# The last three units of a dilated-attention kernel swap their accumulator banks, one score correction moves ahead of a class attention, and one layer norm moves to ScalarE

## The chip, the cores and the metric

The kernel runs on one core of a Trainium2 chip. The metric is the device time of one execution in microseconds (us): 646.79 us is the median of three executions of the kernel before (646.58 to 646.85).

The engines are called as the profile calls them: PE is TensorE (PEld its weight loads), DVE is VectorE, ACT is ScalarE, POOL is GpSimd, and SP is the engine from whose queue nearly all DMAs are issued. Each engine works through its own queue in order, and engines wait for each other through semaphores.

## What is computed

The input is 8 sequences ("batches") of 512 tokens with 128 features. The reference, cut down:

```python
x = x + layernorm(attention(layernorm(x)))     # 16 heads of 64, masked scores, softmax, then w_o
x = x + layernorm(x @ (W + lilora).T + b)      # a small feed-forward layer ("ffn")
# attention mask: same segment of 64 tokens, or a distance of up to 256 that is a multiple of 4
```

## The kernel before

**Units.** The work is cut into 64 units: 8 batches of 8 head pairs. A unit's scores have two parts. The class part holds the keys that share a token's position modulo 4, the local part those of its own segment. Both lie in a PSUM tile `score` of 1536 columns (three banks of 512), of which there are two, for even and odd units. Two more PSUM tiles, `work[0]` and `work[1]`, have one bank each. These eight banks are all that there are.

**The life of a unit.** PE projects (`y`), then makes the scores. DVE turns them and takes the row maxima (`shift`). SP's DMA places the shift into a row of `y_lo`. PE then corrects the scores with it in two steps, `shift_class` (L552) and `shift_local` (L559). ACT takes the exponential (`p`, L945 or L1006) and its f16 upper half `p_hi` (L881, L882). POOL makes the lower half `p_lo` (L450). PE multiplies these with the input: `attend_class` for each of the two heads (L599) and `attend_local` in two turns (L616). ACT copies the result out (`z_sb`, L889 or L940). PE multiplies with the joined value and output weights (`output`, L625) and leaves for each head a bank `u`, whose column 0 holds the softmax denominators. For the even head DVE divides and adds it into `att` (`add_even`, L1041 to L1052). For the odd head ACT scales it (`scale_odd`, L874) and POOL adds it (`add_odd`, L444).

**The end of the program** is written out by hand behind the loop over units, and is where the change lies. Units 60 to 63 are called u60 to u63, batch 6 is b6 and the last batch is b7 (L337 to L344). In the loop every attention uses the `work` banks (`z_work`, `work_banks`). At the end `score[0]` is free after the exponential of u62, so its second and third bank are used too (`z_score`, `score_banks`), and its first bank takes the ffn of b6 (L807, L820). PE's order at the end is: the transposes of `hid` of b6 (L807), the attention of u61 with the two score corrections of u63 in it, the ffn matmuls of b6 (L820), the output of u61, the attention of u62, that of u63, the outputs of u62 and u63 (L625, L847).

The waits that the change touches are these two of PE, since u61's sums go to the banks in which u60's outputs lie:

```python
wait_step(pe, p_ready, u61, 1, 1)
wait_step(pe, added, u60, 1, 1)       # DVE has read work[0]
attend_class(u61, 0, 0)
wait_step(pe, u_scaled, u60, 1, 1)    # ACT has read work[1]
attend_local(u61, 0, 0)
```

**The chain behind it.** ACT's queue holds, in this order: the hid copy (L1001), `scale_odd` of u60, the two z copies of u61, the exponential of u63, its `p_hi`, `scale_odd` of u61, and the z copies of u62 and u63. POOL's holds `add_odd` of u60 and of u61, the joining of both accumulators of b7 (L525), the reciprocal root for the layer norm of b6's ffn (L435, L438) and that batch's last sum `x_out` (L528). DVE's holds the ffn of b6 with its bias (L1215), `add_even` of u61, `p_lo` of u63 (L1222, in two pieces, in POOL's stead), the statistics of the ffn (L1022, L1026), the normalising `f_ln` (`norm_apply`, L1032, four instructions), the additions of u62 (L1232, L1237) and of u63 (L1263, L1269), and then b7's two layer norms with its ffn in halves. The first `a_ln` of b7 (L1256) also waits for b6's `x_out`.

Of the kernel before, what the change touches and what calls it, by code (L numbers as in the profile page):

```python
# [31 lines left out]
DIL = 4  # L32
# [7 lines left out]
HG = 2  # L40
# [47 lines left out]
def wait_step(eng, sem, pos, each, more):  # L88

    wait(eng, sem, pos, each * PAIR, each * pos.s + more)  # L90
# [7 lines left out]
def dilated_attention_lora_block(nc, x, w_q, w_k, w_v, w_o, ffn_w, ffn_b, lora_down, lora_up, down_aux, up_aux, out):  # L98
# [14 lines left out]
    with ExitStack() as ctx:  # L113
# [227 lines left out]
        score_banks = [score[0][:, (1 + h) * 512:(2 + h) * 512] for h in range(HG)]  # L341
        u_banks = [[score[1][:, h * 512:h * 512 + 256] for h in range(HG)], [work[h][:, 0:256] for h in range(HG)]]
        turned_hid = [score[1][:, 1024:1280], score[0][:, 0:256]]
        ffn_banks = [score[0][:, 512:768], score[0][:, 1024:1280]]  # L344

# [190 lines left out]
        def _(pe):  # L536
# [48 lines left out]
            def shift_local(p):  # L585
                local_scores(p, xT_hi, y_lo, False, True).then_inc(shifted, 1)
# [222 lines left out]
            wait_step(pe, p_ready, u61, 1, 1)  # L809
            wait_step(pe, added, u60, 1, 1)  # L810
            attend_class(u61, 0, 0)
            wait_step(pe, u_scaled, u60, 1, 1)
            attend_local(u61, 0, 0)
            shift_class(u63)
            attend_local(u61, 1, 0)
            attend_class(u61, 1, 0)
            shift_local(u63)
            wait_batch(pe, hidT_ready, b6, 1, 1)
            for r in range(DIL):
                last = pe.matmul(score[0][:, r * P:(r + 1) * P], hidT[:, r, :], weffT[:], start=True, stop=True)  # L820
# [12 lines left out]
            wait_step(pe, added, u61, 1, 1)  # L833
            attend_class(u63, 0, 0)
            pe.wait_ge(p63_lo_ready, 2)
            wait_step(pe, u_scaled, u61, 1, 1)
            attend_local(u63, 0, 0)
            attend_local(u63, 1, 0)
            attend_class(u63, 1, 0)
            for h in range(HG):  # L840
                wait_step(pe, z_ready, u62, HG, h + 1)
                output(u62, h, score_banks)
            wait_step(pe, z_ready, u63, HG, HG)
# [20 lines left out]
        def _(act):  # L864
            def scale_odd(pv):

                u = work[1][:].rearrange("q (r d) -> q r d", r=DIL)
# [134 lines left out]
            scale_odd(u60)  # L1002
            copy_z(u61, work_banks)
# [14 lines left out]
        def _(dve):  # L1018
# [15 lines left out]

            def add_even(p):

                u = work[0][:].rearrange("q (r d) -> q r d", r=DIL)
                wait_step(dve, u_done, p, HG, 1)
# [4 lines left out]
                for r in range(DIL):  # L1043
                    if r == DIL - 1:

                        wait_step(dve, u_done, p, HG, HG)
                        wait_step(dve, u_scaled, p, 1, 0)
                        dve.reciprocal(rden[1][:], work[1][:].rearrange("q (r d) -> q r d", r=DIL)[:, :, 0]).then_inc(rden_ready, 1)  # L1048
                    if p.g == 0:
# [165 lines left out]
            dve.tensor_tensor(ffn[:], by_row(score[0][:, 0:512]), bias[:].unsqueeze(1).to_broadcast([P, DIL, D]), ALU.add).then_inc(ffn_ready, 1)  # L1215
            add_even(u61)

# [7 lines left out]
            norm_stats(DIL, ffn, t_stats[2], t_mv[2], stat_step[2], stats_ready[2], b6)  # L1225
            norm_apply(f_ln, ffn, 2, f_ln_ready, b6)

            dve.wait_ge(att_joined, 1)
            for h in range(HG):
                wait_step(dve, u_done, u62, HG, h + 1)  # L1230
                wait_step(dve, (added, u_scaled)[h], u61, 1, 1)
                dve.reciprocal(rden[h][:], by_row(score_banks[h])[:, :, 0]).then_inc(rden_ready, 1)  # L1232
                wait_step(dve, rden_ready, u62, HG, h + 1)
                if h:
                    dve.wait_ge(u62_added, 1)
                for r in range(DIL):
                    last = dve.scalar_tensor_tensor(a[:, r, :], by_row(score_banks[h])[:, r, :], rden[h][:, r:r + 1], a[:, r, :], ALU.mult, ALU.add)  # L1237
                last.then_inc(u62_added, 1)
# [79 lines left out]
```

## Time and profile before

| | us |
|---|---|
| median of three runs | 646.79 |
| the profiled execution, its own time | 647.44 |
| its span, first to last instruction | 645.7 |
| PE busy in the span | 595.6 |
| DVE busy | 538.5 |
| POOL busy | 494.2 |
| ACT busy | 487.9 |
| DVE busy in the last 20.7 us of the span | 15.05 |
| PE busy in the last 20.7 us of the span | 3.08 |

The times of the trace count from the first instruction. Busy shares say little here: the change touches the last three of 64 units and one layer norm, all of it behind 608 us, so the rows to read are those of the end, in order of time, engine by engine. In a timeline each row is a start, a duration, an engine, a line of the kernel, an operation with its output and inputs, and a count of merged instructions. What stands in brackets is the engine's idle time before it and what ended it. A merged row's duration runs from its first start to its last end.

### The profile page before, as it was taken

What the parts mean: (1) busy time and instruction counts of PE and PEld (TensorE: products, weight loads), DVE (VectorE), ACT (ScalarE), POOL (GpSimd) and SP (SyncE); (2) the same over time, 40 slices, a digit from 0 to 9 for tenths busy, and PEclk for the clock granted to TensorE, in tenths of its full rate; (3) what the DMA queues carried; (4) which work ended last, traced back from release to release, by engine and by line L of the source; (5) the groups of instructions that cost most, each with busy time, mean ns of one, the idle gap of its engine ahead of it and who ended that gap; (6) DMA issues with size and microseconds to landing.
All of it is one profiled execution on the core that took longest, in us unless ns stands there. A gap on an engine that the chain in (4) does not pass through costs nothing.

```text
span 645.7 us, 21735 instructions
## 1 busy us (share of the span) xinstructions
PE 595.6 (92%) x8694; PEld 450.5 (70%) x8694; DVE 538.5 (83%) x1612; ACT 487.9 (76%) x815; POOL 494.2 (77%) x296
## 2 busy tenths in 40 slices
PE   6588999999999999999999999999999999999871
PEld 5345777776777767776777767776777767777761
DVE  4366877889889988989889988999889988989676
ACT  1446888887788877887788877887888887888840
POOL 5325679787889778887889778887889787888832
PEclk9588999999999999999999999999999999999995
DMA  5000000000001100100001100100001100000000
GB/s 171 1 2 18 14 7 2 19 19 19 3 3 35 35 2 3 35 19 20 2 2 36 35 2 3 36 19 19 2 3 35 29 9 3 18 20 2 20 18 16
DMA packets 16392, 12.15 MB, mean 19 GB/s; under 512 B 4287, under 2 KB 13988, under 8 KB 16292
## 3 DMA queue, kind: packets, MB, share of 16 engines
q1 hardware_dynamic: 15824, 10.62, 5.6%
q8 instruction: 68, 1.11, 0.7%
q14 instruction: 32, 0.26, 0.1%
q10 hardware_dynamic: 468, 0.15, 0.1%
HBM read 6.44 MB, written 2.10 MB: 13 GB/s over the span
## 4 chain that ended last, share of the span: by engine, by line
PE 71%; DVE 11%; issue 8%; ACT 6%; POOL 2%; DMA 0%; ACTq 0%; DVEq 0%; POOLq 0%
PE work L625 16%; PE score L552 12%; PE work L599 10%; PE score L559 8%; PE work L616 7%; PE work L545 4%; PE score L569 4%; PE work L547 4%; PE work L546 3%; DVE blk_max L1065 2%; DVE turned L1060 2%; ACT y_sb L912 2%; DVE att L1052 1%; ACT p_hi L924 1%; PE work L679 1%
## 5 line engine op out<-in xcount | busy, mean ns | idle before, releaser
L450 POOL TENSOR_TENSOR p_lo<-p,p_hi 128x1536 f16<-128x1536 f32 x63 | 195.7, 3106 | 2.8 <-ACT p_hi L882 2.7
L464 POOL TENSOR_TENSOR y_lo<-y_sb,y_hi 128x1024 f16<-128x1024 f32 x64 | 136.6, 2134 | 71.9 <-ACT y_hi L922 71.9
L1060 DVE STREAM_TRANSPOSE turned<-score 128x1536 f32<-128x1536 f32 x64 | 112.9, 1765 | 22.9 <-PE score L559 22.9
L625 PE MATMUL work<-vo,z_sb 128*128 128x128 f32 x992 | 127.1, 281 | 2.8 <-ACT z_sb L940 2.8
L912 ACT ACTIVATE y_sb<-work 128x512 f32<-128x512 f32 x128 | 76.3, 596 | 69.7 <-PE work L547 66.9
L625 PEld LDWEIGHTS work<-vo,z_sb 128*128 128x128 f32 x992 | 115.4, 191 | 8.9 <-ACT z_sb L940 4.0
L1065 DVE TENSOR_REDUCE blk_max<-turned 128x48 f32<-128x1536 f32 x64 | 112.2, 1753 | 2.2
L945 ACT ACTIVATE p<-score,g_max 128x1536 f32<-128x1536 f32 x63 | 97.1, 1541 | 0.0
L874 ACT ACTIVATE u_sb<-work,rden 128x128 f32<-128x128 f32 x216 | 61.6, 368 | 33.8 <-DVE rden L1048 33.8
L444 POOL TENSOR_TENSOR att_odd<-att_odd,u_sb 128x512 f32<-128x512 f32 x54 | 72.8, 1348 | 8.2 <-ACT u_sb L874 8.2
L922 ACT ACTIVATE y_hi<-y_sb 128x1024 f16<-128x1024 f32 x64 | 67.7, 1057 | 2.0
L1052 DVE SCALAR_TENSOR_TENSOR att<-work,rden,att 128x128 f32<-128x128 f32 x216 | 64.2, 339 | 1.9
L940 ACT ACTIVATE z_sb<-work 128x512 f32<-128x512 f32 x122 | 65.1, 583 | 0.2 <-PE work L599 0.2
L924 ACT ACTIVATE p_hi<-p 128x1024 f16<-128x1024 f32 x62 | 64.6, 1041 | 0.0
L1073 DVE TENSOR_REDUCE quad_max<-blk_max 32x48 f32<-32x48 f32 x256 | 49.1, 192 | 8.1
L545 PE MATMUL work<-xC_hi,g_hi 128*128 128x512 f16 x128 | 50.3, 393 | 2.9 <-DVE g_lo L1198 2.9
L599 PE MATMUL work<-p_hi,xv_hi 128*128 128x128 f16 x504 | 49.3, 220 | 2.7 <-DVE att L1052 1.0
L547 PE MATMUL work<-xC_lo,g_hi 128*128 128x512 f16 x128 | 49.8, 389 | 0.0
L546 PE MATMUL work<-xC_hi,g_lo 128*128 128x512 f16 x128 | 49.7, 388 | 0.0
L599 PEld LDWEIGHTS work<-p_hi,xv_hi 128*128 128x128 f16 x504 | 32.5, 98 | 23.3 <-issue 9.0
L599 PE MATMUL work<-p_hi,xv_lo 128*128 128x128 f16 x504 | 48.7, 219 | 0.0
L599 PE MATMUL work<-p_lo,xv_hi 128*128 128x128 f16 x504 | 48.7, 219 | 0.0
(194 smaller groups left out, 1145.8 us busy)
## 6 DMA issues: line engine op xcount, KB each, us to landing
x_in<-_attn_hidden_states_dram SPq DMA_DIRECT2D x8, 256.0 KB, 3.1
xn<-xn SPq DMA_DIRECT2D x32, 64.0 KB, 2.2
x_res<-_attn_hidden_states_dram SPq DMA_DIRECT2D x8, 256.0 KB, 2.9
out_dram<-x_out SPq DMA_DIRECT2D x7, 256.0 KB, 2.5
y_lo<-shift SPq DMA_DIRECT2D x64, 2.0 KB, 1.7
wq_sb<-in_L_attn_w_q_dram SPq DMA_DIRECT2D x1, 512.0 KB, 4.1
wk_sb<-in_L_attn_w_k_dram SPq DMA_DIRECT2D x1, 512.0 KB, 6.2
wv_sb<-in_L_attn_w_v_dram SPq DMA_DIRECT2D x1, 512.0 KB, 7.2
```

Source lines behind the costliest of these rows:

```text
L444: pool.tensor_tensor(att_odd[p.par][:], att_odd[p.par][:], u_sb[p.s % 2][:], ALU.add).then_inc(added_odd, 1)
L450: pool.tensor_tensor(p_lo[p.s % 4][:], p32[p.s % 2][:], p_hi[p.s % 4][:], ALU.subtract).then_inc(p_ready, 1)
L464: pool.tensor_tensor(y_lo[p.s % 4][:].rearrange("d h g r i -> d (h g r i)"), y_sb[p.s % 2][:].rearrange("d h n -> d (h n)"), y_hi[p.s % 4] ...
L545: pe.matmul(work[h][:], g_hi[:, head, :], xh, start=True, stop=False)
L547: pe.matmul(work[h][:], g_hi[:, head, :], xl, start=False, stop=True).then_inc(y_done, 1)
L552: pe.matmul(half[:, :, r % 2, :], xC[p.par][:, r, :], y[p.s % 4][:, :, :, r, :].rearrange("d h g i -> d (h g) i"), start=False, stop=end a ...
L599: last = pe.matmul(z[h][:, r, :].rearrange("d (g i) -> d g i", i=SI), xv[p.par][:, r, :], pr[p.s % 4][:, col:col + 2 * P].rearrange("k (g ...
L625: last = pe.matmul(to[h][:, r * P:(r + 1) * P], z_sb[p.s % 2][h][:, r * P:(r + 1) * P], vo[:, h * PAIRS_W + p.g, :], start=True, stop=True)
L912: act.activation(y_sb[py.s % 2][:, h, :], work[h][:], ACT.Copy).then_inc(y_copied, 1)
L945: act.activation(p32[pm.s % 2][:], score[pm.s % 2][:], ACT.Exp, scale=exp_scale).then_inc(exp_ready, 1)
L1060: dve.transpose(turned[:], score[p.s % 2][:]).then_inc(turned_ready, 1)
L1065: dve.tensor_reduce(blk_max[:], turned[:].rearrange("q (b k) -> q b k", k=32), AX_X, ALU.max).then_inc(blk_max_ready, 1)
```

## The change

It does three things, all in the part written by hand.

1. **Banks.** u61's sums and outputs go to `score_banks`, u62's to `work_banks`, u63's to `score_banks`: each the other way round than before. So u61 no longer waits for u60's banks. u62 now carries the waits for u60 (`added`, `u_scaled`), and u63's waits for u61 stay, for other banks. The second half of u63's outputs goes to `score_banks` and the last ffn to the `work` banks.
2. **Order.** `shift_local` of u63 stands in front of `attend_class(u61, 1)` and no longer behind it.
3. **f_ln of b6** is applied by ACT, as `f_ln = ffn * rstd + off`, behind its last z copy. DVE makes only `off = -mean * rstd` (one instruction of 4 columns, `t_off`) where it had four instructions of 128 columns.

```diff
-        u_banks = [[score[1][:, h * 512:h * 512 + 256] for h in range(HG)], [work[h][:, 0:256] for h in range(HG)]]
+        u_banks = [[score[1][:, h * 512:h * 512 + 256] for h in range(HG)], [score[0][:, (1 + h) * 512:(1 + h) * 512 + 256] for h in range(HG)]]
-        ffn_banks = [score[0][:, 512:768], score[0][:, 1024:1280]]
+        ffn_banks = [work[0][:, 0:256], work[1][:, 0:256]]
...
             wait_step(pe, p_ready, u61, 1, 1)
-            wait_step(pe, added, u60, 1, 1)
-            attend_class(u61, 0, 0)
-            wait_step(pe, u_scaled, u60, 1, 1)
-            attend_local(u61, 0, 0)
+            attend_class(u61, 0, 0, z_score)
+            attend_local(u61, 0, 0, z_score)
             shift_class(u63)
-            attend_local(u61, 1, 0)
-            attend_class(u61, 1, 0)
+            attend_local(u61, 1, 0, z_score)
             shift_local(u63)
+            attend_class(u61, 1, 0, z_score)
...
-                output(u61, h)
+                output(u61, h, score_banks)
 
             wait_step(pe, p_ready, u62, 1, 1)
-            attend_class(u62, 0, 0, z_score)
-            attend_local(u62, 0, 0, z_score)
-            attend_local(u62, 1, 0, z_score)
-            attend_class(u62, 1, 0, z_score)
+            wait_step(pe, added, u60, 1, 1)
+            attend_class(u62, 0, 0)
+            wait_step(pe, u_scaled, u60, 1, 1)
+            attend_local(u62, 0, 0)
+            attend_local(u62, 1, 0)
+            attend_class(u62, 1, 0)
...
-            scale_odd(u61)
-            copy_z(u62, score_banks)
-            copy_z(u63, work_banks)
+            scale_odd(u61, score_banks[1])
+            copy_z(u62, work_banks)
+            copy_z(u63, score_banks)
+            act.wait_ge(off_ready, 2)
+            for r in range(DIL):
+                last = act.activation(f_ln[:, r, :], ffn[:, r, :], ACT.Identity, bias=t_off[:, r:r + 1], scale=t_rstd[2][:, r:r + 1])
+            last.then_inc(f_ln_ready, 1)
...
-            norm_apply(f_ln, ffn, 2, f_ln_ready, b6)
+            wait_batch(dve, rstd_ready[2], b6, 1, 1)
+            wait_batch(dve, hid_ready, b6, 1, 1)
+            dve.scalar_tensor_tensor(t_off[:], t_mv[2][:, :, 0], -1.0, t_rstd[2][:], ALU.mult, ALU.mult).then_inc(off_ready, 1)
```

The rest of the diff gives `scale_odd` and `add_even` the bank as an argument and names the new banks where outputs of u62 and u63 are made and read.

**How the instructions stand now.** On PE, where the attention of u61 begins, the program had the transposes of hid and then two waits for u60:

```order
L807 MATMUL score<-ident,hid 128x128 [waits exp_ready,hid_ready]
L807 MATMUL score<-ident,hid 128x128 x3
L599 MATMUL work<-p_hi,xv_hi 128x128 [waits added,p_ready]
L599 MATMUL work<-p_hi,xv_hi 128x128 x3
L599 MATMUL work<-p_hi,xv_lo 128x128 x4
L599 MATMUL work<-p_lo,xv_hi 128x128 x4
L616 MATMUL work<-p_hi,xv_hi 128x4x16 [waits u_scaled]
```

and now has

```order
L807 MATMUL score<-ident,hid 128x128 [waits exp_ready,hid_ready]
L807 MATMUL score<-ident,hid 128x128 x3
L599 MATMUL score<-p_hi,xv_hi 128x128 [waits p_ready]
L599 MATMUL score<-p_hi,xv_hi 128x128 x3
L599 MATMUL score<-p_hi,xv_lo 128x128 x4
L599 MATMUL score<-p_lo,xv_hi 128x128 x4
L616 MATMUL score<-p_hi,xv_hi 128x4x16 x8
```

The waits `added` and `u_scaled` are gone from u61, and its output rows name `score`.

Further on in PE's queue, from the class correction of u63 (L552, which waits for the shift's DMA, `shift_placed1`) to the ffn of b6, the program had

```order
L552 MATMUL score<-y_lo,xC_hi 128x16x16 [waits shift_placed1]
L552 MATMUL score<-y_lo,xC_hi 128x16x16 x3
L616 MATMUL work<-p_hi,xv_hi 128x4x16 [waits z_half_done]
L616 MATMUL work<-p_hi,xv_hi 128x4x16 x7
L616 MATMUL work<-p_hi,xv_lo 128x4x16 x8
L616 MATMUL work<-p_lo,xv_hi 128x4x16 x8
L599 MATMUL work<-p_hi,xv_hi 128x128 x4
L599 MATMUL work<-p_hi,xv_lo 128x128 x4
L599 MATMUL work<-p_lo,xv_hi 128x128 x4
L559 MATMUL score<-y_lo,xT_hi 64x2x64 x8
L820 MATMUL score<-weffT,hidT 128x128 [waits hidT_ready]
```

and now has

```order
L552 MATMUL score<-y_lo,xC_hi 128x16x16 [waits shift_placed1]
L552 MATMUL score<-y_lo,xC_hi 128x16x16 x3
L616 MATMUL score<-p_hi,xv_hi 128x4x16 [waits z_half_done]
L616 MATMUL score<-p_hi,xv_hi 128x4x16 x7
L616 MATMUL score<-p_hi,xv_lo 128x4x16 x8
L616 MATMUL score<-p_lo,xv_hi 128x4x16 x8
L559 MATMUL score<-y_lo,xT_hi 64x2x64 x8
L599 MATMUL score<-p_hi,xv_hi 128x128 x4
L599 MATMUL score<-p_hi,xv_lo 128x128 x4
L599 MATMUL score<-p_lo,xv_hi 128x128 x4
L818 MATMUL score<-weffT,hidT 128x128 [waits hidT_ready]
```

The eight matmuls of L559 stand three rows higher, and the class attention that ends u61's sums stands behind them.

On DVE, from the statistics of b6's ffn to the first addition of u62, the program had

```order
L1026 BN_AGGR t_mv<-t_stats 128x2 [waits stat_step2]
L1026 BN_AGGR t_mv<-t_stats 128x2 x3
L1032 TENSOR_SCALAR f_ln<-ffn,t_mv,t_rstd 128x128 [waits rstd_ready2]
L1032 TENSOR_SCALAR f_ln<-ffn,t_mv,t_rstd 128x128 x3
L1232 RECIPROCAL rden<-score 128x4 [waits added,u_done,att_joined]
L1237 SCALAR_TENSOR_TENSOR att<-score,rden,att 128x128 [waits rden_ready]
```

and now has

```order
L1030 BN_AGGR t_mv<-t_stats 128x2 [waits stat_step2]
L1030 BN_AGGR t_mv<-t_stats 128x2 x3
L1232 SCALAR_TENSOR_TENSOR t_off<-t_mv,t_rstd 128x4 [waits hid_ready,rstd_ready2]
L1238 RECIPROCAL rden<-work 128x4 [waits added,u_done,att_joined]
L1243 SCALAR_TENSOR_TENSOR att<-work,rden,att 128x128 [waits rden_ready]
```

One small instruction stands where four stood, with the same wait for POOL's reciprocal root; the four are on ACT now, last in its queue ahead of b7's two hid copies.

## Rows read from the trace of the kernel before

**Rows 1.** The page: the span, and the chain that ended last, by engine.

```profile
span 645.7 us, 21735 instructions
PE 71%; DVE 11%; issue 8%; ACT 6%; POOL 2%; DMA 0%; ACTq 0%; DVEq 0%; POOLq 0%
```

**Rows 2.** Timeline of PE, the end of the program.

```profile
608.00 0.63 PE L807 MATMUL score<-ident,hid 128*128 128x128 f32 x4
609.64 0.38 PE L599 MATMUL work<-p_hi,xv_hi 128*128 128x128 f16 x4 [1.01 <-DVE att L1052]
...
611.04 0.29 PE L616 MATMUL work<-p_hi,xv_hi 64*128 64x64 f16 x8 [0.57 <-ACT u_sb L874]
...
611.49 0.61 PE L552 MATMUL score<-y_lo,xC_hi 128*128 128x256 f16 x4
612.04 0.29 PE L616 MATMUL work<-p_hi,xv_hi 64*128 64x64 f16 x8
...
612.49 0.40 PE L599 MATMUL work<-p_hi,xv_hi 128*128 128x128 f16 x4
...
613.27 0.41 PE L559 MATMUL score<-y_lo,xT_hi 128*64 128x128 f16 x8
613.61 1.16 PE L820 MATMUL score<-weffT,hidT 128*128 128x128 f32 x8
614.61 1.95 PE L625 MATMUL work<-vo,z_sb 128*128 128x128 f32 x16
...
621.38 2.00 PE L625 MATMUL score<-vo,z_sb 128*128 128x128 f32 x16
```

**Rows 3.** Timeline of ACT, the end of the program.

```profile
603.53 1.65 ACT L929 ACTIVATE hid<-x_mid,t_off,t_rstd 128x128 f32<-128x128 f32 x4
...
609.85 1.13 ACT L874 ACTIVATE u_sb<-work,rden 128x128 f32<-128x128 f32 x4
612.60 0.60 ACT L889 ACTIVATE z_sb<-work 128x512 f32<-128x512 f32 x1 [1.62 <-PE work L616]
613.38 0.60 ACT L889 ACTIVATE z_sb<-work 128x512 f32<-128x512 f32 x1 [0.17 <-PE work L599]
613.87 1.53 ACT L1006 ACTIVATE p<-score,g_max 128x1536 f32<-128x1536 f32 x1
...
616.92 1.13 ACT L874 ACTIVATE u_sb<-work,rden 128x128 f32<-128x128 f32 x4
```

**Rows 4.** Timeline of POOL, the end of the program.

```profile
618.13 1.85 POOL L444 TENSOR_TENSOR att_odd<-att_odd,u_sb 128x512 f32<-128x512 f32 x1 [4.26 <-ACT u_sb L874]
...
621.75 1.02 POOL L438 TENSOR_TENSOR t_rstd<-t_var,neg_half 128x4 f32<-128x4 f32 x1
623.99 1.27 POOL L528 TENSOR_TENSOR x_out<-f_ln,x_mid 128x512 f32<-128x512 f32 x1 [1.23 <-DVE f_ln L1032]
```

**Rows 5.** Timeline of DVE, the end of the program.

```profile
602.18 0.22 DVE L1155 SCALAR_TENSOR_TENSOR t_off<-t_mv,t_rstd 128x4 f32<-128x4 f32 x1
...
615.70 0.18 DVE L1041 RECIPROCAL rden<-work 128x4 f32<-128x4 f32 x1 [0.20 <-PE work L625]
...
617.03 1.82 DVE L1222 TENSOR_TENSOR p_lo<-p,p_hi 128x1024 f16<-128x1024 f32 x2
...
619.77 0.38 DVE L1026 BATCH_NORM_AGGREGATE t_mv<-t_stats 128x2 f32<-128x6 f32 x4
622.80 1.11 DVE L1032 TENSOR_SCALAR f_ln<-ffn,t_mv,t_rstd 128x128 f32<-128x128 f32 x4 [2.65 <-POOL t_rstd L438]
623.83 0.18 DVE L1232 RECIPROCAL rden<-score 128x4 f32<-128x4 f32 x1
...
631.62 0.60 DVE L1256 TENSOR_SCALAR a_ln<-att,t_mv,t_rstd 128x128 f32<-128x128 f32 x2
```

**Rows 6.** The shift's DMA, line L372: all 64, time to landing.

```profile
L372 SPq DMA_DIRECT2D y_lo<-shift x64: 502/508/585, 41.5 to 608.2; - x64
...
DMA to landing us min/median/max: 1.6/1.7/2.8
```

More of the change, by code:

```diff
@@ L823, in _ @@
                 wait_step(pe, z_ready, u61, HG, h + 1)
-                output(u61, h)
+                output(u61, h, score_banks)
             wait_step(pe, p_ready, u62, 1, 1)
-            attend_class(u62, 0, 0, z_score)
-            attend_local(u62, 0, 0, z_score)
-            attend_local(u62, 1, 0, z_score)
-            attend_class(u62, 1, 0, z_score)
+            wait_step(pe, added, u60, 1, 1)
[4 more added lines that the diff above has]
+            attend_class(u62, 1, 0)
             pe.wait_ge(p63_lo_ready, 1)
             wait_step(pe, added, u61, 1, 1)
-            attend_class(u63, 0, 0)
+            attend_class(u63, 0, 0, z_score)
             pe.wait_ge(p63_lo_ready, 2)
             wait_step(pe, u_scaled, u61, 1, 1)
-            attend_local(u63, 0, 0)
-            attend_local(u63, 1, 0)
-            attend_class(u63, 1, 0)
+            attend_local(u63, 0, 0, z_score)
+            attend_local(u63, 1, 0, z_score)
+            attend_class(u63, 1, 0, z_score)
             for h in range(HG):
                 wait_step(pe, z_ready, u62, HG, h + 1)
-                output(u62, h, score_banks)
+                output(u62, h)
             wait_step(pe, z_ready, u63, HG, HG)
@@ L864, in _, with scale_odd @@
         def _(act):
-            def scale_odd(pv):
-                u = work[1][:].rearrange("q (r d) -> q r d", r=DIL)
+            def scale_odd(pv, bank=work[1][:]):
+                u = bank.rearrange("q (r d) -> q r d", r=DIL)
                 to = att_odd[pv.par] if pv.g == 0 else u_sb[pv.s % 2]
@@ L1002, in _ @@
             scale_odd(u60)
-            copy_z(u61, work_banks)
+            copy_z(u61, score_banks)
             wait_step(act, shifted, u63, 1, 1)
@@ L1033, in norm_apply, with add_even @@
                 last.then_inc(ready, 1)
-            def add_even(p):
-                u = work[0][:].rearrange("q (r d) -> q r d", r=DIL)
+            def add_even(p, banks=work_banks):
+                u, v = (t.rearrange("q (r d) -> q r d", r=DIL) for t in banks)
                 wait_step(dve, u_done, p, HG, 1)
@@ L1047, in add_even @@
                         wait_step(dve, u_scaled, p, 1, 0)
-                        dve.reciprocal(rden[1][:], work[1][:].rearrange("q (r d) -> q r d", r=DIL)[:, :, 0]).then_inc(rden_ready, 1)
+                        dve.reciprocal(rden[1][:], v[:, :, 0]).then_inc(rden_ready, 1)
                     if p.g == 0:
@@ L1215, in _ @@
             dve.tensor_tensor(ffn[:], by_row(score[0][:, 0:512]), bias[:].unsqueeze(1).to_broadcast([P, DIL, D]), ALU.add).then_inc(ffn_ready, 1)
-            add_even(u61)
+            add_even(u61, score_banks)
             for k, cols in enumerate((slice(0, CLS), slice(CLS, SC))):
@@ L1231, in _ @@
                 wait_step(dve, (added, u_scaled)[h], u61, 1, 1)
-                dve.reciprocal(rden[h][:], by_row(score_banks[h])[:, :, 0]).then_inc(rden_ready, 1)
+                dve.reciprocal(rden[h][:], by_row(work_banks[h])[:, :, 0]).then_inc(rden_ready, 1)
                 wait_step(dve, rden_ready, u62, HG, h + 1)
@@ L1236, in _ @@
                 for r in range(DIL):
-                    last = dve.scalar_tensor_tensor(a[:, r, :], by_row(score_banks[h])[:, r, :], rden[h][:, r:r + 1], a[:, r, :], ALU.mult, ALU.add)
+                    last = dve.scalar_tensor_tensor(a[:, r, :], by_row(work_banks[h])[:, r, :], rden[h][:, r:r + 1], a[:, r, :], ALU.mult, ALU.add)
                 last.then_inc(u62_added, 1)
```

## The prediction

> **What bounds the end now.** I read the page's chain first: over the whole span it runs through PE for 71% of the time [rows 1]. The change touches only work behind 608 us, so what matters is which engine is late there. I then read the timelines of the end, PE first.
>
> PE stands still twice at the start of u61: 1.01 us until DVE has added u60's even head, and 0.57 us until ACT has scaled its odd head [rows 2]. Neither is data that u61 needs. Both only free banks. From 611.04 on PE's rows follow one another.
>
> What PE delays is ACT: after `scale_odd` of u60 (609.85 + 1.13 = 610.98) it idles 1.62 us for u61's sums, copies them at 612.60 and 613.38, and begins u63's exponential at 613.87. Its own queue then leads to `scale_odd` of u61 at 616.92 [rows 3]. POOL takes that up at 618.13 with 4.26 us of idle time before it, and comes to the reciprocal root at 621.75, done at 622.77 [rows 4]. DVE has waited for this 2.65 us. It normalises with four instructions from 622.80, and begins u62's additions at 623.83 [rows 5]. From there to the end DVE is the bound (15.05 of the last 20.7 us busy in the table), in work that the change leaves as it was. So the gain is what the start of u62's additions, at 623.83, gains.
>
> **Part 1, the banks.** Without its two waits u61's first class attention follows the transposes of hid, which are over by 608.00 + 0.63 = 608.63. One class attention takes 613.27 - 612.49 = 0.78 and one turn of the local one 611.49 - 611.04 = 0.45 [rows 2]. So PE comes to u63's class correction at 609.86 at the latest, not at 611.49. That needs the shift's DMA, whose wait is hidden today: the last of 64 starts at 608.2, and they land after 1.6 to 2.8 us, 1.7 in the median [rows 6]. I take 1.7: 609.9, so PE waits next to nothing there. Everything behind it in PE's queue, and nothing else, waits for a late one.
>
> From the correction (611.49) to the ffn matmuls (613.61) PE needs 2.12 us [rows 2], in either order. These begin at 609.9 + 2.12 = 612.02, and PE is **1.59 us** earlier, through u61's output (614.61 to 613.02) to u62's (621.38 to 619.79). u62's new waits cost nothing: u60's banks were read by 610.98, and PE comes there at about 614.8. u63's waits for u61's banks are those of before, on DVE and ACT work that moves too.
>
> **Part 2, the order.** On ACT the exponential of u63 stands behind the copy of u61's second head, which begins 613.38 - 612.49 = 0.89 after that head's class attention begins; the exponential follows 613.87 - 613.38 = 0.49 later [rows 2, 3]. Now class correction (0.55), local turn (0.45) and local correction (613.61 - 613.27 = 0.34) stand ahead of this class attention: it begins at 609.9 + 1.34 = 611.24, the copy at 612.13, the exponential at 612.62. That is 1.25 us earlier than 613.87. With the old order it would be 1.59: the move **costs** ACT 0.34 us, since the exponential's own condition, u63's corrections, is not what ends last. `scale_odd` of u61 begins 3.05 us behind the exponential [rows 3]: at 615.67, done at 616.80, against 618.05 before.
>
> **POOL.** `add_odd` of u61 took 1.85 us, where `x_out`, a sum of the same shape, took 1.27 [rows 4]. The other 0.58 us fall beside DVE's two `p_lo` instructions (617.03 to 618.85), and POOL ends 619.98 - 618.85 = 1.13 us after them [rows 4, 5]. `p_lo` follows `add_even` of u61, which waited for PE's output at 615.70 [rows 5], so it moves by PE's 1.59 us and ends at 617.26. POOL could begin at 616.88. I take the end as tied to `p_lo`: 617.26 + 1.13 = 618.39, 1.59 earlier. Bounds: no stall gives 616.88 + 1.27 = 618.15 (1.83 earlier), the whole stall again 618.73 (1.25 earlier). The middle one is nearest to the row, because the overlap is still there. So the 0.34 us of part 2 are covered by this stall. The joining and the reciprocal root follow in POOL's queue as before: done at 621.18, and DVE goes on at 621.21.
>
> The Trainium skill ("SBUF — State Buffer", "Who interferes with whom") says that a VectorE instruction with two SBUF inputs and a GpSimd one that reads SBUF take one shared pair of ports by turns, whichever issues first, for the whole instruction. The 1.85 us row agrees, and by the rule alone POOL's 1.27 us would start when `p_lo` ends, for a gain of 1.45 instead of 1.59.
>
> **Part 3, f_ln.** DVE loses 623.83 - 622.80 = 1.03 us. It gains one `t_off` of 4 columns; the same instruction took 0.22 us at 602.18 [rows 5]. Bounds for the step to the next instruction: 0.1 (half of it) and 0.45 (twice). I take 0.22: **0.81 us** saved, and u62's additions begin at 621.43. PE must have left u62's first head there by then: u61's was read 615.70 - 614.61 = 1.09 us after its output began, with DVE waiting, so u62's is there at 619.79 + 1.09 = 620.88, with 0.55 us to spare.
>
> ACT applies f_ln behind its last z copy, when its queue is empty: the same four instructions for hid took 1.65 us [rows 3], from 621.45 to 623.1, and POOL's sum of 1.27 us [rows 4] ends at 624.4. Nobody waits for it before `a_ln` of b7, at 631.62 - 2.40 = 629.22 [rows 5]. So this costs nothing; were the 4.8 us gone, each us of f_ln would be a us of time.
>
> A rule speaks against it: the Trainium skill ("ScalarE: Activation LUTs", "Rules for kernel authors") leaves plain multiplies and adds to VectorE. The rows agree on the price, 1.65 against 1.11 us; followed, the gain would be 1.59 and the time 645.2. The trace speaks for the move all the same, because only DVE's time lies on the path.
>
> **Sum.** 623.83 - 621.43 = 1.59 + 0.81 = 2.40 us. The span goes from 645.7 to 643.3. The profiled execution took 647.44, 1.74 outside its span, which I leave, and 0.65 over the median. So 645.04 for such an execution, and 646.79 - 2.40 = **644.4** against the median. Its own range: least 1.25 + (1.03 - 0.45) = 1.83; most 623.83 - 620.88 = 2.95, where PE stops DVE: 643.8 to 645.0.
>
> **Rivals.**
>
> *POOL first.* If `add_odd` of u61 reads before DVE's second `p_lo` does, DVE stands still for it, the other way round than now. For it: the two shift by different amounts, 1.25 and 1.59. Against it: that `p_lo` begins at about 616.6, 0.3 us ahead of POOL's 616.88. Then POOL ends at 618.15 and `p_lo` at 618.15 + 0.61 = 618.76 (a third of its 1.82, an estimate by size), 1.5 late. u63's local attention, due at 619.79 - 0.78 - 2 x 0.45 = 618.11, waits 0.65, of which 0.55 are spare at u62. The statistics, which end 620.15 - 618.85 = 1.3 us behind `p_lo` [rows 5], come at 620.06, some 0.2 too late for POOL's root. About 0.2 lost: 644.6.
>
> *A late shift (the slower side).* PE now asks for the shift 1.7 us after its issue, where it had 3.3. Each us of a later landing moves all behind it. The longest of 64, 2.8 us, gives 2.40 - 1.1 = 1.3: 645.5. It is slower than before from a landing of 1.7 + 2.4 = 4.1 us on; at 5.5, twice the longest, 648.2. Against it: the landings recorded, and the shift's DMA stands ahead of the change on every queue.
>
> *The banks bring nothing*, because PE or ACT is held elsewhere, and only part 3 stays: 646.79 - 0.81 = 646.0. For it: ACT's queue has no more than 0.1 us between `scale_odd` of u60 and the first copy. Against it: each of its terms has its row.
>
> *t_off is no relief*, since DVE then waits for PE: only 1.59, 645.2. For it: 0.55 us of spare time is little.
>
> **Chances.** The forecast 0.70; POOL first 0.08; t_off no relief 0.08; a shift late by up to 1.1 us 0.04; the banks bring nothing 0.06; slower through the shift 0.04. A measurement of this kernel can tell 0.2%, 1.3 us, from no change, so faster means below 645.5: the first three and half of the late shifts, 0.88. Same: the other half and the banks that bring nothing, 0.08. Slower: 0.04. The range 643.8 to 645.4 takes the forecast's own and the rivals up to 645.2, with 0.2 more for the part of a late shift; it leaves out the rest, under 2 in 10.
>
> **What would show it.** Right: PE's L599 directly behind L807 with no idle time, L552 at about 609.9; u63's exponential 1.2 to 1.3 us earlier, not 1.6; `add_odd` of u61 shorter than 1.85; one 0.22 us `t_off` in front of the first reciprocal of u62 at about 621.4; four f_ln rows on ACT, with `x_out` long done before `a_ln`; from there the same rows, 2.4 us earlier. Wrong: idle time at L552 for the DMA of the shift, DVE's `p_lo` stretched beyond 1.82, DVE idle at u62's reciprocal for PE, or `a_ln` waiting for POOL's `x_out`.

## The result, and the profile of the changed kernel

The changed kernel takes 642.22 us in the median of 20 executions (640.89 to 646.30). The kernel before, timed beside it, takes 646.68 (20 executions, 643.24 to 648.44). The ratio on record, 0.9953 with an interval of 0.9937 to 0.9970, is taken over all executions and is not that of the two medians (0.9931); by it the change is worth 3.0 us, from 1.9 to 4.1. The forecast was 644.4, from 643.8 to 645.4: the direction held, the time fell below the range.

Executions of either kernel lie in two groups some 3 us apart, so all that were timed of both, on several chips, are counted here, divided at the widest gap of each list:

| | lower group: executions, median | upper group: executions, median | all: median, mean |
|---|---|---|---|
| before | 30 (642.4 to 645.4), 643.59 | 58 (646.2 to 648.8), 647.22 | 646.76, 646.14 |
| after | 19 (640.9 to 643.0), 641.57 | 25 (644.2 to 646.3), 644.74 | 644.34, 643.54 |

Group against group the change is worth 2.0 and 2.5 us, and over all executions 2.4 in the median and 2.6 in the mean. In the first 20 executions of the changed kernel 12 lay in the lower group, in those of before 6: so the median there fell into the lower group for the one and into the upper for the other. The three runs on which the forecast stood (646.58 to 646.85) were all of the upper one.

**Where the profiled executions part.** The profiled execution of the changed kernel took 641.03 us, with a span of 639.3, 6.4 us less than before [rows 1]. From its page, the span, PE's granted clock in 40 slices and the chain by engine:

```profile
span 639.3 us, 21737 instructions
...
PEclk9799999999999999999999999999999999999995
...
PE 71%; DVE 12%; issue 8%; ACT 5%; POOL 2%; DMA 0%; ACTq 0%; DVEq 0%; POOLq 0%
```

The transposes of hid (L807) are the last work that the change leaves alone. They begin at 603.87, where they began at 608.00 [rows 2]: 4.13 of the 6.4 us are there before the first changed instruction. In the page of before the row of the clock is this:

```profile
PEclk9588999999999999999999999999999999999995
```

The table by stretches shows the place. Its columns are the stretch, its length, the busy time (and instructions) of PE, PEld, DVE, ACT and POOL, the granted clock of PE, the DMA share and GB/s. Of the kernel before:

```profile
18.00:26.00 8.00, 2.46 (x6) 0.68 (x6) 4.40 (x9) 4.46 (x8) 1.45 (x1) 0.55 0.00 0
26.00:36.00 10.00, 9.42 (x49) 6.63 (x50) 0.12 (x1) 2.20 (x6) 4.61 (x3) 0.51 0.01 2
46.00:60.00 14.00, 11.87 (x82) 6.60 (x83) 8.59 (x30) 6.70 (x11) 7.17 (x5) 0.76 0.08 20
```

Of the changed kernel:

```profile
18.00:26.00 8.00, 1.46 (x6) 0.51 (x6) 4.33 (x9) 4.18 (x8) 1.58 (x1) 0.86 0.00 0
26.00:36.00 10.00, 9.55 (x54) 6.66 (x55) 0.99 (x1) 2.44 (x7) 4.46 (x3) 0.60 0.01 2
46.00:60.00 14.00, 12.02 (x167) 7.96 (x165) 11.51 (x30) 10.35 (x16) 8.47 (x5) 1.00 0.08 21
```

The clock column is a mean over two levels, 1.2 GHz (0.5) and 2.4 GHz (1.0). In the kernel before, PE ran nearly the whole of 18 to 36 us at the lower level, and about half of 46 to 60 again. In the changed kernel the fall came later and not a second time: from 46 to 60 us PE did 167 matmuls where it did 82. The code of this start is the same in both. By the third unit's exponential, at 63.83 us before and 59.70 after, the whole 4.13 us are there, and they stay the same up to the changed end. The mean granted clock of each execution of the change, which its record gives, fits this: 0.975 on average in the lower group and 0.970 in the upper.

**The changed end.** To take the start out, the end is measured from the start of L807 to the end of the span: 645.7 - 608.00 = 37.70 us before, 639.3 - 603.87 = 35.43 after. That is **2.27 us**; forecast were 2.40. The rows of after are read here as they stand; 4.13 more puts them on the clock of the rows of before. PE (start, duration, engine, line, operation, count, and in brackets the idle time before it):

```profile
603.87 0.63 PE L807 MATMUL score<-ident,hid 128*128 128x128 f32 x4
604.34 0.39 PE L599 MATMUL score<-p_hi,xv_hi 128*128 128x128 f16 x4
...
605.75 0.61 PE L552 MATMUL score<-y_lo,xC_hi 128*128 128x256 f16 x4
...
606.75 0.41 PE L559 MATMUL score<-y_lo,xT_hi 128*64 128x128 f16 x8
607.10 0.40 PE L599 MATMUL score<-p_hi,xv_hi 128*128 128x128 f16 x4
...
607.56 0.39 PE L599 MATMUL score<-p_lo,xv_hi 128*128 128x128 f16 x4
607.78 1.11 PE L818 MATMUL score<-weffT,hidT 128*128 128x128 f32 x8
608.73 1.95 PE L625 MATMUL score<-vo,z_sb 128*128 128x128 f32 x16
```

Both stalls of [rows 2] are gone: L599 follows the transposes directly. u61's output begins 4.86 us behind L807, where it was 6.61: 1.75 earlier. The weight load of L552, in the view of PEld, shows the one wait that came in their place:

```profile
605.75 0.33 PEld L552 LDWEIGHTS score<-y_lo,xC_hi 128*128 128x128 f16 x4 [0.25 <-DMA y_lo<-shift]
```

ACT, to be read against [rows 3]:

```profile
607.98 0.60 ACT L889 ACTIVATE z_sb<-score 128x512 f32<-128x512 f32 x1 [0.52 <-PE score L599]
608.47 1.53 ACT L1006 ACTIVATE p<-score,g_max 128x1536 f32<-128x1536 f32 x1
...
611.52 1.12 ACT L874 ACTIVATE u_sb<-score,rden 128x128 f32<-128x128 f32 x4
...
617.12 1.65 ACT L1013 ACTIVATE f_ln<-ffn,t_off,t_rstd 128x128 f32<-128x128 f32 x4 [0.82 <-DVE t_off L1232]
```

POOL, against [rows 4]:

```profile
612.72 1.38 POOL L444 TENSOR_TENSOR att_odd<-att_odd,u_sb 128x512 f32<-128x512 f32 x1 [2.98 <-ACT u_sb L874]
...
615.87 1.02 POOL L438 TENSOR_TENSOR t_rstd<-t_var,neg_half 128x4 f32<-128x4 f32 x1
618.85 1.26 POOL L528 TENSOR_TENSOR x_out<-f_ln,x_mid 128x512 f32<-128x512 f32 x1 [1.96 <-ACT f_ln L1013]
```

DVE, against [rows 5]:

```profile
611.15 1.82 DVE L1226 TENSOR_TENSOR p_lo<-p,p_hi 128x1024 f16<-128x1024 f32 x2
...
616.92 0.16 DVE L1232 SCALAR_TENSOR_TENSOR t_off<-t_mv,t_rstd 128x4 f32<-128x4 f32 x1 [2.65 <-POOL t_rstd L438]
617.03 0.18 DVE L1238 RECIPROCAL rden<-work 128x4 f32<-128x4 f32 x1
...
619.87 0.61 DVE L1275 SCALAR_TENSOR_TENSOR att<-score,rden,att 128x128 f32<-128x128 f32 x2
620.95 0.61 DVE L1275 SCALAR_TENSOR_TENSOR att<-score,rden,att 128x128 f32<-128x128 f32 x2 [0.47 <-DVE att L1275]
...
625.20 0.60 DVE L1262 TENSOR_SCALAR a_ln<-att,t_mv,t_rstd 128x128 f32<-128x128 f32 x2
```

u62's additions (the reciprocal at 617.03) begin 13.16 us behind L807, where they began 15.83 behind it: 2.67 earlier, more than forecast. Then a new gap opens in the middle of u63's first four additions: 0.47 us in which DVE waits for nothing but its own instruction before. The four take 620.95 + 0.61 - 619.87 = 1.69 us; in the kernel before they took 1.32, unbroken. That 0.37 is nearly all of what goes from 2.67 to 2.27.

### The profile page after: what moved, and what is told of

It reads as the page before. It is cut to its first block, busy times and chain, and to the rows that moved or that the text cites. A ratio compares the mean times of both kernels' runs of the same rounds, so it can differ in the third digit from the quotient of the medians.

```text
span 639.3 us, 21737 instructions
## 1 busy us (share of the span) xinstructions
PE 589.8 (92%) x8694; PEld 447.7 (70%) x8694; DVE 537.6 (84%) x1609; ACT 489.3 (77%) x819; POOL 493.8 (77%) x296
## 4 chain that ended last, share of the span: by engine, by line
PE 71%; DVE 12%; issue 8%; ACT 5%; POOL 2%; DMA 0%; ACTq 0%; DVEq 0%; POOLq 0%
PE work L625 16%; PE score L552 12%; PE work L599 10%; PE score L559 8%; PE work L616 7%; PE work L545 4%; PE score L569 4%; PE work L547 3%; PE work L546 3%; DVE blk_max L1069 2%; DVE turned L1064 2%; ACT y_sb L912 2%; ACT p_hi L924 1%; DVE att L1056 1%; PE work L679 1%
## 5 line engine op out<-in xcount | busy, mean ns | idle before, releaser
L599 PE MATMUL work<-p_hi,xv_hi 128*128 128x128 f16 x496 | 48.6, 220 | 1.7
L599 PE MATMUL work<-p_lo,xv_hi 128*128 128x128 f16 x496 | 47.9, 219 | 0.0
L599 PE MATMUL work<-p_hi,xv_lo 128*128 128x128 f16 x496 | 47.9, 219 | 0.0
L599 PEld LDWEIGHTS work<-p_hi,xv_hi 128*128 128x128 f16 x496 | 32.1, 98 | 22.1 <-issue 7.7
```

Source lines behind the costliest of these rows:

```text
L599: last = pe.matmul(z[h][:, r, :].rearrange("d (g i) -> d g i", i=SI), xv[p.par][:, r, :], pr[p.s % 4][:, col:col + 2 * P].rearrange("k (g ...
```

## Experiments

In the tables below "end part" is always L807 (its transposes of hid, whatever its line is there) to the end of the span. It came out at 37.70, 37.68, 37.69 and 37.72 us in four profiles of the kernel before and at 35.43, 35.38, 35.44, 35.40 and 35.38 in five of the change, so single profiles tell 0.1 us there, where whole times can't. (The page gives a span to 0.1 us, so the second decimal of an end part is good to 0.05 only.)

### The start

The changed kernel again, unedited, in a second comparison.

> The changed kernel itself, to see how its executions and those of the kernel before spread on one chip. Theory (chance at the start): both spread over two groups some 3 us apart, since TensorE's granted clock falls to half in some executions between 20 and 60 us, long before the changed part; group against group the change gains 2.3 us (low ones 643.3 to 641.1, high ones 646.7 to 644.5), and the medians differ by anything from 0 to 5 us, as the groups happen to be filled. Rival (the change itself makes 4.5 us): nearly every execution of the changed kernel is 4 to 5 us under nearly every one of the kernel before.

Measured: 644.63 (640.94 to 645.97, 12 executions) against 646.91 (643.53 to 648.50, 19); ratio 0.9963 (0.9943 to 0.9983). The profiled execution began L807 at 607.62, not 603.87, with an end part of 35.38. So the 4.13 us are not the change's.

Then both kernels with PE's idle time at the start filled by transposes of the identity into banks that are overwritten later. It adds work whose results nobody reads:

```diff
+            for n in range(24):
+                pe.transpose(work[1][:, 0:P], ident[:], ident[:])
             step(0, LAG_Y)
...
             pe.wait_ge(wv_ready, 2)
+            for n in range(44):
+                pe.transpose(score[1][:, 0:P], ident[:], ident[:])
```

and 11 and 18 more into `work[0]` behind the two small products of the lora weights.

> The kernel before, with 24, 44, 11 and 18 transposes of the identity into free banks where TensorE stands idle at the start (15.5, 21, 44 and 53 us). Theory (chance at the start): the granted clock stays at full speed from 0 to 60 us, the spread between executions shrinks from 3 us or more to under 1 us, and the time falls below the lower group, to 635 to 641. Rival (the spread comes from elsewhere): the executions still stand in two groups 3 us apart.

> The changed kernel with the same idle stretches filled. Theory: 2.1 to 2.5 us under the filled kernel before, with hardly any spread, which is the gain of the change alone. Rival (the changed end gives 4.5 us, or less than 1, once the start is the same): that difference instead.

| | median, us | executions | ratio to before | L807 at | end part |
|---|---|---|---|---|---|
| before, filled | 640.95 | 8, 638.95 to 642.61 | 0.9928 (0.9902 to 0.9953) | 599.52 | 37.68 |
| after, filled | 638.64 | 6, 637.10 to 640.58 | 0.9889 (0.9858 to 0.9919) | 603.46 | 35.44 |

The filling alone brings the kernel before some 6 us, more than the whole change; the expectations wanted a spread under 1 us with it. The filled pair stands 2.31 apart, close to the 2.24 of its end parts. The spread did not go: the filled change's own profile still shows a fall (granted clock 0.66 from 26 to 36 us). So the filling was made fuller: 53 and 20 transposes for 44 and 18, 12 for 11, and 6 and 12 more ahead of and behind the first projections.

```diff
+            for n in range(6):
+                pe.transpose(work[1][:, 0:P], ident[:], ident[:])
             for s in range(LAG_Y):
                 step(0, s)
+            for n in range(12):
+                pe.transpose(work[1][:, 0:P], ident[:], ident[:])
```

> The kernel before, with the start filled with more idle-time transposes than in the earlier filled pair (24, 53, 12, 20, and 6 and 12 ahead of the first score weights). Theory: the spread of some 3 us between executions comes from PE's granted clock at the start, so a fuller fill should narrow it: least to most under 2.5 us where the earlier filling had 3.7, and the median no higher than 641.0; the end part, from hid's transposes to the end of the span, 37.7 us. Rival (the spread comes from something else): 3.5 us again.

> The whole change with the same fuller filling. Theory: 2.2 to 2.7 us below the filled kernel before of the same call, from the median, and an end part of 35.4 us with the 0.47 us idle between the second and third addition of u63.

| | median, us | executions | L807 at | end part |
|---|---|---|---|---|
| before, fuller | 641.73 | 6, 640.93 to 642.75 | 602.01 | 37.69 |
| after, fuller | 638.76 | 5, 638.67 to 638.92 | 601.50 | 35.40 |

The spread fell from 3.5 us to 0.25 for the change and from 3.7 to 1.8 for the kernel before, as the theory had it, though the median of the latter (ratio 0.9918, 0.9896 to 0.9940) came out 0.7 above the 641.0 expected. For the change the ratio is 0.9872 (0.9846 to 0.9897). The medians are 2.97 apart, a little over the 2.7 expected; in the profiled executions 0.5 is the start (602.01 against 601.50). The 0.25 rests on five executions: those of the change with this filling and three small instructions more (below) spread over 1.9 us. The stretches of the change, in this profile at the full clock throughout:

```profile
18.00:26.00 8.00, 7.67 (x66) 6.79 (x64) 5.45 (x14) 4.76 (x9) 1.13 (x2) 1.00 0.00 0
26.00:36.00 10.00, 9.54 (x83) 7.19 (x82) 3.56 (x3) 4.87 (x11) 6.44 (x4) 1.00 0.01 2
46.00:60.00 14.00, 13.98 (x178) 10.85 (x179) 11.78 (x36) 11.05 (x17) 10.94 (x6) 1.00 0.08 22
```

Last, does the change itself make the lower group more frequent? Both kernels, unedited, beside each other on the chip of the second comparison.

> The change itself, once more, beside the kernel before on the same chip. Theory (chance): about as many of its executions below 643.3 us as there are of the kernel before below 645.6, some 4 in 10 in both, and the two lower groups 2.3 us apart. Rival (the change shifts the share): half or more of its executions in the lower group, a quarter or less of those of the kernel before. End part again 35.4 us.

> The kernel before as a kernel of its own, against itself. Both theories: a ratio of 1 within 0.002, two groups of executions near 643.5 and 647.3 us. It adds executions to count: by chance some 4 in 10 below 645.6, by the rival a quarter or less.

Of the change 3 of 12 executions lay in the lower group, of the kernel before 15 of 34 (8 of 22 and 7 of 12). The rival wanted the opposite and finds no support in these counts; over all executions it is 19 of 44 and 30 of 88. The 12 of 20 in the first comparison look like chance, though counts of this size don't prove it. The ratios are 0.9967 (0.9943 to 0.9991) and, of before against itself, 0.9987 (0.9961 to 1.0013); end parts 35.38 and 37.72.

Six profiles are of kernels without filling (one of them, with three small instructions more, comes below). In them PE spent, between 12 and 60 us, 10.2 us at 1.2 GHz where L807 came at 603.87 and 603.93, 17.1 where it came at 606.98, 20.5 at 607.32, and 23.9 at 607.62 and 608.00. Of the ten profiles with a filling six show no such time, and four still 3.4 to 6.8 us. Two of these four have the fuller filling (the single executions of 641.26 and 642.9 below, for which a full clock was expected), so it makes the falls rarer (two profiles of its seven, against two of three) and does not rule them out.

### The three parts

Part 3 alone, on the kernel before, with the first filling:

```diff
             copy_z(u63, work_banks)
+            act.wait_ge(off_ready, 2)
+            for r in range(DIL):
+                last = act.activation(f_ln[:, r, :], ffn[:, r, :], ACT.Identity, bias=t_off[:, r:r + 1], scale=t_rstd[2][:, r:r + 1])
+            last.then_inc(f_ln_ready, 1)
...
-            norm_apply(f_ln, ffn, 2, f_ln_ready, b6)
+            wait_batch(dve, rstd_ready[2], b6, 1, 1)
+            wait_batch(dve, hid_ready, b6, 1, 1)
+            dve.scalar_tensor_tensor(t_off[:], t_mv[2][:, :, 0], -1.0, t_rstd[2][:], ALU.mult, ALU.mult).then_inc(off_ready, 1)
```

> The filled kernel before with part 3 alone: f_ln of the last batch but one on ScalarE, t_off on VectorE; banks and order as before. Theory (the terms of the prediction hold one by one): 0.8 to 0.95 us under the filled kernel before, and the first reciprocal of u62 follows t_off after 0.1 to 0.2 us. Rival (VectorE then waits for TensorE, or stalls later in u63's additions): under 0.5 us.

Parts 1 and 2 without part 3, the same edit the other way round, with the fuller filling (as all that follow but the last):

> Parts 1 and 2 alone: banks and order as changed, f_ln on VectorE as before; the start filled with transposes (more of them than in the earlier filled kernels). Measured as the end part, from the start of the transposes of hid (37.70 us before, 35.43 with the whole change) to the end of the span. Theory (the terms add up, and the 0.47 us of VectorE's idle time in u63's additions come with part 3): 37.70 - 1.75 = 35.95, and no idle time between u63's first four additions. Rival (that idle time comes with the banks): 36.4. Also: with the start filled the granted clock is full from 0 to 60 us, and the span is 635 us or less.

The whole change without part 2:

```diff
+            attend_class(u61, 1, 0, z_score)
             shift_local(u63)
-            attend_class(u61, 1, 0, z_score)
```

> The whole change but for its part 2: shift_local of u63 stands behind the class attention of u61 again. Theory (the 0.34 us that the order costs ScalarE are hidden by VectorE's p_lo): u63's exponential 0.34 us earlier against the transposes of hid (4.60 us behind them with the change, so 4.26), add_odd of u61 stalled the longer, 1.6 to 1.75 us, and the end part within 0.1 us of 35.43. Rival (POOL then reads first and VectorE's p_lo stands still for it): p_lo stretched from 1.82 to 2.5 or more, the end part 0.1 to 0.3 us longer. Second rival (the order is worth something in itself): 0.2 us longer or more, with the exponential no earlier.

| | time, us | end part | gain in it | the 0.47 us gap |
|---|---|---|---|---|
| part 3 alone | 641.52 (6 executions, 639.94 to 642.53) | 37.15 | 0.55 | there |
| parts 1 and 2 | 641.26 (one execution) | 35.95 | 1.75 | not there |
| parts 1 and 3 | 642.9 (one execution) | 35.60 | 2.10 | there |

0.55 and 1.75 make 2.30, so the parts add up to the whole. The median of part 3 alone (ratio 0.9928, 0.9900 to 0.9956) stands 0.6 above that of the filled kernel before: so small a part is lost in the spread, and only the end part tells it. Part 3 falls short of its expectation by the gap, which comes with `t_off` even on the kernel before. The third row holds the order's price. On ACT the exponential of u63 begins 4.27 us behind L807 in the old order and 4.60 in the new: the move costs ACT 0.33, as forecast. Then, of the old order, POOL, DVE and PE:

```profile
614.13 1.85 POOL L444 TENSOR_TENSOR att_odd<-att_odd,u_sb 128x512 f32<-128x512 f32 x1 [2.65 <-ACT u_sb L886]
```

```profile
613.03 1.81 DVE L1238 TENSOR_TENSOR p_lo<-p,p_hi 128x1024 f16<-128x1024 f32 x2
```

```profile
607.49 0.61 PE L552 MATMUL score<-y_lo,xC_hi 128*128 128x256 f16 x4
...
608.95 0.39 PE L599 MATMUL score<-p_lo,xv_hi 128*128 128x128 f16 x4
609.26 0.41 PE L559 MATMUL score<-y_lo,xT_hi 128*64 128x128 f16 x8
609.61 1.16 PE L830 MATMUL score<-weffT,hidT 128*128 128x128 f32 x8
610.60 1.95 PE L625 MATMUL score<-vo,z_sb 128*128 128x128 f32 x16
```

POOL's `add_odd` begins 0.32 earlier than in the new order (8.53 behind L807, against 8.85) but takes 1.85 instead of 1.38 us, and ends 1.14 behind `p_lo`, in the new order 1.13. So the start is worth nothing, and `p_lo` sets the end. By the Trainium skill ("SBUF — State Buffer", "Who interferes with whom") POOL would take the ports for its whole sum when `p_lo` gives them back, 1.27 us by the row of `x_out`; the rows agree on who waits for whom, and 1.13 is what they show.

PE shows why the new order is the better one all the same, by 0.17 in the end part, more than the 0.1 that was expected, and by 0.15 at u62's reciprocal, whose rows are finer (618.91 - 605.60 = 13.31 us behind L807, against 13.16). From L552 to the ffn it needs 609.61 - 607.49 = 2.12 us in the old order and 607.78 - 605.75 = 2.03 in the new one. The last part of the class attention is followed by L559 after 0.31 us here, and by the ffn after 0.22 there. The ffn itself is followed by u61's output 0.99 and 0.95 us later.

### The gap of 0.47 us

Two explanations were open. The gap belongs to a place in DVE's stream of instructions, or to what runs just ahead of it: ACT's f_ln (over at 618.77 in the changed kernel), POOL's `x_out` (620.11) and its store, which SP issues until 620.48, the moment at which the gap begins:

```profile
620.13 0.35 SPq L398 DMA_DIRECT2D out_dram<-x_out  x1
```

One kernel moves the place, by three tiny instructions ahead of `t_off`:

```diff
+            for n in range(3):
+                dve.memset(pad[:, n:n + 1], 0.0)
             wait_batch(dve, rstd_ready[2], b6, 1, 1)
```

> The whole change, with three tiny memsets on VectorE ahead of t_off, where it waits for POOL anyway: as many instructions in its stream as before the change. Theory A (the 0.47 us of idle time between u63's second and third addition is bound to a place in VectorE's instruction stream, 15 instructions behind t_off's): it moves three instructions ahead, behind a reciprocal or into a place with slack, and the end part is 35.0 to 35.43. Theory B (it comes from what runs beside it, the store of x_out): it stays where it is, 0.47 us, and the end part is 35.43.

The other moves the neighbours, by holding f_ln on ACT until u63's first two additions are done:

```diff
+            act.wait_ge(half_even, 1)
             act.wait_ge(off_ready, 2)
```

> The whole change, with ScalarE's f_ln held back until u63's first two additions are done, so that x_out's sum and its store come some 3.4 us later, still ahead of a_ln. Theory A (place in the instruction stream): the 0.47 us stay between u63's second and third addition, end part 35.43. Theory B (the store of x_out, whose issue on SP ends just as VectorE falls idle): they vanish or move to where the store now is, end part 35.0 if they fall into slack.

With the three instructions the gap is gone (638.32 in one execution, end part 35.06). DVE there:

```profile
611.88 0.08 DVE L1244 MEMSET pad<- 128x1 f32 x3
614.58 0.16 DVE L1247 SCALAR_TENSOR_TENSOR t_off<-t_mv,t_rstd 128x4 f32<-128x4 f32 x1 [2.63 <-POOL t_rstd L439]
...
617.53 1.32 DVE L1290 SCALAR_TENSOR_TENSOR att<-score,rden,att 128x128 f32<-128x128 f32 x4
```

SP issues the store here at the same point of u63's additions: it is done 0.62 us after they begin, in the changed kernel 0.61. Yet no gap follows:

```profile
617.80 0.35 SPq L399 DMA_DIRECT2D out_dram<-x_out  x1
```

With f_ln late the gap stays where it was, though f_ln now begins inside it, at 618.60, and `x_out` and its store come behind it (639.94 in one execution, end part 36.24). DVE:

```profile
617.96 0.61 DVE L1288 SCALAR_TENSOR_TENSOR att<-score,rden,att 128x128 f32<-128x128 f32 x2
619.04 0.61 DVE L1288 SCALAR_TENSOR_TENSOR att<-score,rden,att 128x128 f32<-128x128 f32 x2 [0.47 <-DVE att L1288]
...
620.62 0.99 DVE L1270 TENSOR_SCALAR t_var<-t_mv 128x2 f32<-128x2 f32 x1
```

and POOL:

```profile
620.32 1.26 POOL L528 TENSOR_TENSOR x_out<-f_ln,x_mid 128x512 f32<-128x512 f32 x1 [5.35 <-ACT f_ln L1026]
```

So the place in the stream decides it. The traces say more of the place. Counted by the trace's records, waits included, the instruction behind the gap is the 2112th of DVE's stream in all eight profiles that have the gap. Pauses of over 0.15 us in which DVE waits for nothing but itself stand at only two more places, in all sixteen profiles: 0.50 us ahead of its 320th and of its 1856th instruction (both L1030 in the changed kernel, at 125.83 and 547.79). The three numbers lie 6 x 256 and 256 apart. Where the 2112th is another instruction, u63's second addition with f_ln on DVE or its first with the memsets, no pause is seen. So the number is not the whole condition, and what happens at that place stays open.

The experiment shows a second thing: `t_var`, 0.17 us elsewhere, takes 0.99, until POOL's sum is over. That is the 0.8 us by which this end part is longer than the 35.43 expected.

Two kernels tell whether the three instructions pay in whole executions, with the fuller filling and with none:

> The whole change with three tiny memsets of DVE ahead of t_off, same filling. Theory (idle time tied to a place in DVE's stream): end part 35.06 us again, the four additions of u63 unbroken, median 0.3 to 0.4 below the whole change with the same filling and 2.6 to 3.0 below the filled kernel before. Rival (the single look was a chance): the idle time is back and the median stands level with the whole change.

> The change with the three memsets and without any filling. Theory: each of its executions starts as those of the change do, so it spreads over 3 to 5 us, the lowest near 640.6 and the upper ones near 644.3, both 0.35 below the change's; its ratio to the kernel before is 0.995 give or take 0.002, so the 0.35 us can't be seen in the median but only in the end part, 35.06 us.

| | median, us | executions | ratio to before | end part |
|---|---|---|---|---|
| with the filling | 638.59 | 5, 638.47 to 640.41 | 0.9876 (0.9851 to 0.9900) | 35.12 |
| without | 644.38 | 9, 640.73 to 645.45 | 0.9949 (0.9919 to 0.9979) | 35.07 |

In three profiles out of three the gap is gone and the end part is 0.3 shorter. In the medians 0.17 are left (638.76 to 638.59), less than the 0.3 to 0.4 expected and less than these executions can tell. The first of the two (change, filling and three instructions) is 8.5 us under the kernel before on its chip (647.07) and beats both kernels; what it adds to the change is nearly all the filling's.

## Why the prediction missed, point by point

**The step that failed** is the last line of the sum: "645.04 for such an execution, and 646.79 - 2.40 = 644.4 against the median", with a range made of the terms of the change alone. It took the start of the program as fixed. The three times shown (646.58 to 646.85) looked like a kernel that repeats within 0.3 us, but the executions of this kernel spread over 5 us, by what clock PE is granted before 60 us, and all three lay in the upper group. The page had shown the cause, 5, 8 and 8 tenths of PE's clock in the second to the fourth slice, and the forecast put no price on it. Shown in its place: two groups some 3 us apart in either kernel, whose shares change from sample to sample (12 of 20 of the change in the lower one, then 4 of 12 and 3 of 12). Set against the upper group, 644.4 is near what was measured (644.74), and over all executions of both kernels the medians are 2.42 apart. The 642.22 comes from a sample with 12 of 20 in the lower group.

**The sum.** Forecast 2.40, shown 2.27 in the end part:

- *Banks*, forecast 1.59 for PE: 1.75. The bound by the shift's DMA was right within 0.02 (L552 1.88 us behind L807, forecast 1.90, with 0.25 us of wait). The mistake was "2.12 us, in either order": the new order takes 2.03, and the ffn another 0.05 less.
- *Order*, forecast to cost ACT 0.34, hidden by POOL's stall: 0.33, and hidden. That it also shortens PE's stretch was not seen; without it the end part is some 0.15 longer.
- *POOL*, end tied to `p_lo`: 1.13 us behind it in both, so the end moved by PE's 1.75, and the reciprocal root with it.
- *t_off*, forecast 0.22 for the step: 616.92 to 617.03, 0.11 us, at the lower bound. 0.92 saved, not 0.81.
- *Behind u62's additions*, "in work that the change leaves as it was": not so. 1.75 + 0.92 = 2.67 at u62's additions, then the gap takes 0.37 and rounding and small steps 0.03.
- *f_ln on ACT*, forecast at nothing: 1.65 us on ACT, `x_out` over at 620.11, `a_ln` at 625.20 without a wait. The rule of the Trainium skill ("ScalarE: Activation LUTs", "Rules for kernel authors") would have kept it on DVE; parts 1 and 2 alone do that, and are 0.52 us longer in the end part. On this path the row decides.

That 2.40 lies within 0.13 of 2.27 is in part luck: two terms were too small, by 0.16 and 0.11, and a pause of 0.37 was missing.

**The rivals.** *POOL first* fell: `p_lo` takes 1.82 us as before. *A late shift* fell by the 0.25 us at L552. *The banks bring nothing* fell by the kernel without part 3 (1.75). *t_off no relief* fell: DVE goes from `t_off` to the reciprocal without waiting for PE, which began u62's output at 615.50, 1.53 us ahead.

## What to carry to other kernels

Before a forecast of less than 1% is set against a few times, see whether the base itself has more than one level: a granted clock under full at the start is a term with a price (3 us between the groups here), and belongs into the range. Measure a late change by the stretch from the last unchanged instruction to the end; here that told 0.1 us where executions spread over 5. And an idle engine at the start can cost more than the end of the program has to give: the transposes that kept PE busy were worth 5 to 6 us, the change 2.3.

## What the runs showed of the hardware

- **The clock at the start differs between executions of one program.** In the profile of before PE stood still for 2.94 us ahead of 18.47 us, and ran at 1.2 GHz for most of 18 to 36 us; in that of the change, with the same code and the same 2.94 us of standing still (ahead of 18.40), the fall came only at 23.7 us. With PE's idle time filled the granted clock stayed at 2.4 GHz in six profiles of ten, and fell for 3.4 to 6.8 us in the others, against 10.2 to 23.9 us in the six without filling. The filling is not free: with the fuller one L807 came at 602.01, with the first at 599.52, both in the kernel before and at the full clock. What sets the moment of the fall in an execution was not found.
- **DVE can pause by place.** 0.47 us between two like instructions, in all eight profiles with `t_off` and no memsets ahead of it, in none of the three with them, and in none of the five in which DVE applies f_ln. It stands ahead of the 2112th instruction of DVE's stream, and the only like pauses stand ahead of the 320th and the 1856th.
- **A small DVE instruction can wait for a whole POOL one.** `t_var` of 2 columns, issued 0.30 us behind POOL's sum of 512, ended at 621.61, with the sum at 621.58. The Trainium skill ("SBUF — State Buffer", "Who interferes with whom") says that such a `tensor_scalar` can take the ports that DVE shares with GpSimd and then blocks until they are free; the rows agree.
